# Adding a residual with accumulating DMAs instead of VectorE rows in a split-precision non-local block

## What was changed

ScalarE now computes z * scale + shift from `z_sb` into the row buffer in one activation, as soon as that buffer's earlier store has landed. GpSimd then issues a DMA that adds the row of x from DRAM into the buffer (`accum_op=ALU.add`), and SyncE waits for that DMA and issues the store, at the places of its stream where it loaded x before. VectorE's row operations, the plain loads of x into the rows and ScalarE's DMA issues are gone.

```diff
@@ SyncE
-            def load_res(b, n):
-                slot = n % NFIN
-                if not (isinstance(b, int) and b == 0 and n < NFIN):
-                    sp.wait_ge(out_landed[slot], 16 * (b * (MZ // NFIN) + n // NFIN))
-                sp.dma_start(fin[slot], x_v[b, :, ROWS[n], :]).then_inc(res_landed[slot], 16)
+            def store(b, n):
+                late = isinstance(b, int) and b >= LAST - 1
+                if late and n >= NFIN:
+                    sp.wait_ge(last_landed[n - NFIN], 16 * (b - LAST + 2))
+                elif isinstance(b, int) and b == LAST:
+                    sp.wait_ge(res_landed[n], 16 * b * (MZ // NFIN))
+                else:
+                    sp.wait_ge(res_landed[n % NFIN], 16 * (b * (MZ // NFIN) + n // NFIN) + 16)
+                sp.sem_inc(sp_waited, 1)
+                row = (fin + last_fin)[n if late else n % NFIN]
+                sp.dma_start(out_v[b, :, ROWS[n], :], row).then_inc(out_landed[n % NFIN], 16)
...
                 for q in range(3):
                     load_x(b + 1, 0, q)
-                if first:
-                    sp.wait_ge(rowsum_ready, 1)
-                else:
-                    load_res(b - 1, NFIN)
-                    load_res(b - 1, NFIN + 1)
+                if not first:
+                    store(b - 1, 0)
+                    store(b - 1, 1)
                 load_x(b + 1, 0, 3)
                 if not first:
-                    load_res(b - 1, NFIN + 2)
-                    load_res(b - 1, NFIN + 3)
+                    store(b - 1, 2)
+                    store(b - 1, 3)
                 load_x(b + 1, 1, 0)
                 load_x(b + 1, 1, 1)
-                for n in range(NFIN):
-                    load_res(b, n)
+                if not first:
+                    for n in range(NFIN, MZ):
+                        store(b - 1, n)
                 load_x(b + 1, 1, 2)
                 load_x(b + 1, 1, 3)
@@ ScalarE
             def finish(b, n0, n1):
...
-                    act.wait_ge(fin_scaled, MZ * b + n + 1)
-                    nc.scalar.activation(row, row, ACT.Identity,
-                                         bias=shift_b[:, m:m + 1]).then_inc(fin_done, 1)
-                    if last:
-                        continue
-                    act.wait_ge(fin_done, MZ * b + n + 1)
-                    act.dma_start(out_v[b, :, m, :], row).then_inc(out_landed[n % NFIN], 16)
+                    if n == n0:
+                        act.wait_ge(ab_ready, b + 1)
...
+                    elif isinstance(b, int) and b == LAST:
+                        act.wait_ge(out_landed[n % NFIN], 16 * LAST * (MZ // NFIN))
+                    elif not (isinstance(b, int) and b == 0 and n < NFIN):
+                        act.wait_ge(out_landed[n % NFIN], 16 * (b * (MZ // NFIN) + n // NFIN))
+                    act.sem_inc(act_waited, 1)
+                    nc.scalar.activation(row, z_sb[:, m, :], ACT.Identity, bias=shift_b[:, m:m + 1],
+                                         scale=scale_a[:, m:m + 1]).then_inc(fin_scaled, 1)
@@ VectorE: scale() and all its calls are removed
-                    nc.vector.scalar_tensor_tensor(out=row, in0=z_sb[:, m, :],
-                                                   scalar=scale_a[:, m:m + 1], in1=row,
-                                                   op0=ALU.mult, op1=ALU.add).then_inc(fin_scaled, 1)
@@ GpSimd
+            def add_x(b, n0, n1):
+                late = isinstance(b, int) and b >= LAST - 1
+                for n in range(n0, n1):
+                    row = (fin + last_fin)[n if late else n % NFIN]
+                    pool.wait_ge(fin_scaled, MZ * b + n + 1)
+                    pool.sem_inc(pool_waited, 1)
+                    landed = last_landed[n - NFIN] if late and n >= NFIN else res_landed[n % NFIN]
+                    pool.dma_start(row, x_v[b, :, ROWS[n], :], accum_op=ALU.add).then_inc(landed, 16)
...
             with pool.Fori(1, NB // 2 - 1) as c:
                 channel_factors(2 * c - 1)
+                add_x(2 * c - 1, 0, 4)
                 y_sums(2 * c, 0)
+                add_x(2 * c - 1, 4, MZ)
...
             channel_factors(LAST)
+            add_x(LAST, 0, MZ)
```

More of the change, by code:

```diff
@@ L330, in _ @@
             for b in (LAST - 1, LAST):
[L331 to L345, removed]
+                for n in range(MZ):
+                    store(b, n)
             for slot in range(NFIN):
@@ L663, in finish @@
             def finish(b, n0, n1):
-                last = isinstance(b, int) and b == LAST
                 late = isinstance(b, int) and b >= LAST - 1
@@ L669, in finish @@
                     row = (fin + last_fin)[n if late else n % NFIN]
-                    act.wait_ge(fin_scaled, MZ * b + n + 1)
-                    nc.scalar.activation(row, row, ACT.Identity,
-                                         bias=shift_b[:, m:m + 1]).then_inc(fin_done, 1)
-                    if last:
-                        continue
-                    act.wait_ge(fin_done, MZ * b + n + 1)
-                    act.dma_start(out_v[b, :, m, :], row).then_inc(out_landed[n % NFIN], 16)
+                    if n == n0:
+                        act.wait_ge(ab_ready, b + 1)
+                    if isinstance(b, int) and b == LAST - 1 and n >= NFIN:
+                        if n == NFIN:
+                            act.wait_ge(x_lo_ready, 2 * PAIRS * NB)
+                        elif n == NFIN + 2:
+                            act.wait_ge(y_lo_ready, KZ * STAGES * LAST)
+                    elif isinstance(b, int) and b == LAST:
[5 more added lines that the diff above has]
+                                         scale=scale_a[:, m:m + 1]).then_inc(fin_scaled, 1)
             def az_split(raw, j):
@@ L1096, in body @@
                     variance(b - 1, odd)
-                    scale(b - 1, 0, 2)
                 if not last:
                     split_x(b + 1, 0, 0)
-                if not first:
-                    scale(b - 1, 2, 4)
                 u_to_w(b, 1, odd)
@@ L1107, in body @@
                         y_split(b, 2, k, odd)
-                    scale(b - 1, 4, 5)
                     for k in range(KZ):
                         y_split(b, 1, k, odd)
-                    scale(b - 1, 5, MZ)
                     for k in range(KZ):
@@ L1122, in body @@
                     split_x(b + 1, 0, 2)
-                    if not first:
-                        scale(b - 1, 5, 7)
                     split_x(b + 1, 0, 3)
-                    if not first:
-                        scale(b - 1, 7, MZ)
                     u_to_w(b + 1, 0, 1 - odd)
@@ L1158, in _ @@
             variance(LAST, 0)
-            scale(LAST, 0, MZ)
         @block.gpsimd
@@ L1173, in channel_factors @@
                 if not (isinstance(b, int) and b == 0):
-                    pool.wait_ge(fin_done, MZ * b)
+                    pool.wait_ge(fin_scaled, MZ * b)
                 pool.sem_inc(pool_waited, 1)
@@ L1240, in _ @@
             channel_factors(0)
+            add_x(0, 0, 4)
             y_sums(1, 1)
+            add_x(0, 4, MZ)
             with pool.Fori(1, NB // 2 - 1) as c:
                 channel_factors(2 * c - 1)
+                add_x(2 * c - 1, 0, 4)
                 y_sums(2 * c, 0)
+                add_x(2 * c - 1, 4, MZ)
                 channel_factors(2 * c)
+                add_x(2 * c, 0, 4)
                 y_sums(2 * c + 1, 1)
+                add_x(2 * c, 4, MZ)
             channel_factors(LAST - 2)
+            add_x(LAST - 2, 0, 4)
             y_sums(LAST - 1, 0)
+            add_x(LAST - 2, 4, MZ)
             channel_factors(LAST - 1)
+            add_x(LAST - 1, 0, 4)
             y_sums(LAST, 1)
+            add_x(LAST - 1, 4, MZ)
             pool.wait_ge(y_lo_ready, KZ * (STAGES * LAST + 4))
```

## The computation

```python
# x: (16, 1024, 32, 32) float32; Wt, Wp, Wg: (512, 1024); Wz: (1024, 512)
t = jnp.einsum('oc,bchw->bohw', Wt, x)
p = jnp.einsum('oc,bchw->bohw', Wp, x)
g = jnp.einsum('oc,bchw->bohw', Wg, x)
y = _rbf_kernel(t, p, g)      # att = sum over an image of (powers of p) * g; y = att . (powers of t)
z = jnp.einsum('oc,bchw->bohw', Wz, y)
mu = jnp.mean(z, axis=(1, 2, 3), keepdims=True)
var = jnp.mean((z - mu) ** 2, axis=(1, 2, 3), keepdims=True)
zn = (z - mu) * jax.lax.rsqrt(var + EPS)
zn = zn * gn_w[None, :, None, None] + gn_b[None, :, None, None]
return zn + x                 # the residual add
```

## The kernel as it stood

| what | value |
|---|---|
| time, median of 3 runs | 2722.09 us |
| time of the profiled execution | 2723.58 us |
| its span | 2721.8 us |
| PE / DVE / ACT / POOL busy, share of span | 95% / 73% / 32% / 21% |
| L1008, DVE row operation, 1300 to 2600 us | 112 in 169.6 us |
| one image, PE busy from 2402.50 to 2406.50 us | 0.10 of 4.00 us |
| granted TensorE clock, 2397 to 2402.5, 2406.5 to 2412, 2412 to 2417.5 us | 1.00, 0.69, 1.00 |
| end: L1184 shift_b of the last image, start | 2706.89 us |
| end: last two stores issued by SyncE from | 2716.79 us |
| end: bytes moved per us while the last rows are stored | 402 to 410 GB/s |

### Its profile

One profiled execution on the slowest core, in us unless ns is written; L12 is line 12 of the kernel. 1 busy time (PEld: TensorE's weight loads), 2 busy tenths in 40 slices (PEclk: granted clock), 3 DMA queues, 4 the chain that ended last, 5 costly groups with the idle time before them and its releaser, 6 DMA issues.

```text
span 2721.8 us, 33927 instructions
## 1 busy us (share of the span) xinstructions
PE 2584.7 (95%) x11202; PEld 2123.0 (78%) x11202; DVE 1979.6 (73%) x2789; ACT 878.1 (32%) x1295; POOL 570.6 (21%) x274
## 2 busy tenths in 40 slices
PE   6999999999999999999999999999999999999995
PEld 5778777777877777778888777877787778777784
DVE  8776677777666777776677767776777667776868
ACT  4222222222222222223432443334333433244333
POOL 4321223333212333320110111011100111011102
PEclk8999999999999999999999999999999999999998
DMA  4111111111111111112333443335333443244334
GB/s 155 47 47 62 63 46 62 46 46 46 62 62 47 61 53 49 48 50 93 140 116 104 168 172 130 122 135 181 139 122 124 178 163 124 102 170 170 126 133 159
DMA packets 111385, 280.56 MB, mean 103 GB/s; under 512 B 7840, under 2 KB 7840, under 8 KB 111264
## 3 DMA queue, kind: packets, MB, share of 16 engines
q1 hardware_dynamic: 93984, 216.04, 23.4%
q10 hardware_dynamic: 17280, 62.92, 5.8%
HBM read 211.82 MB, written 67.11 MB: 102 GB/s over the span
## 4 chain that ended last, share of the span: by engine, by line
PE 68%; DVE 13%; issue 10%; ACT 5%; ACTq 1%; DVEq 0%; POOL 0%; POOLq 0%
PE bank_b L355 12%; PE bank_a L355 12%; PE bank_a L356 11%; PE bank_b L356 11%; PE bank_a L357 11%; PE bank_b L357 11%; ACT fin L671 3%; DVE flat_t L810 3%; DVE split_b L792 3%; DVE fin L1008 2%; DVE flat_t L798 1%; DVE y_lo L924 1%; ACTq L676 1%; DVE x_lo L909 1%; ACT x_hi L611 1%
## 5 line engine op out<-in xcount | busy, mean ns | idle before, releaser
L792 DVE TENSOR_TENSOR split_b<-flat_t,split_b 128x512 fp32r<-128x512 f32 x448 | 442.2, 993 | 351.1 <-ACT split_b L535 350.9
L535 ACT CAST split_b<-flat_t 128x512 fp32r<-128x512 f32 x448 | 279.5, 625 | 902.7 <-PE bank_a L357 429.5
L1188 POOL TENSOR_TENSOR flat_t<-flat_t 128x1024 f32<-128x1024 f32 x128 | 349.0, 2736 | 867.0 <-DVE split_b L792 862.7
L355 PE MATMUL bank_b<-split_b,split_a 128*128 128x512 f32 x768 | 301.3, 392 | 28.9 <-DVE split_b L792 28.8
L355 PE MATMUL bank_a<-split_b,split_a 128*128 128x512 f32 x768 | 302.3, 394 | 21.9 <-DVE split_b L792 21.5
L356 PE MATMUL bank_a<-split_b,split_a 128*128 128x512 f32 x768 | 301.1, 392 | 0.0
L357 PE MATMUL bank_a<-split_b,split_a 128*128 128x512 f32 x768 | 301.0, 392 | 0.0
L356 PE MATMUL bank_b<-split_b,split_a 128*128 128x512 f32 x768 | 300.0, 391 | 0.0
L357 PE MATMUL bank_b<-split_b,split_a 128*128 128x512 f32 x768 | 300.0, 391 | 0.0
L1222 POOL TENSOR_TENSOR y_raw<-y_raw 128x1024 f32<-128x1024 f32 x64 | 185.1, 2892 | 297.8 <-DVE y_raw L917 269.1
L924 DVE TENSOR_TENSOR y_lo<-y_raw,y_hi 128x512 fp32r<-128x512 f32 x218 | 181.6, 857 | 88.0 <-ACT y_hi L651 88.0
(11 more groups left out here) (119 smaller groups left out, 5019.6 us busy)
## 6 DMA issues: line engine op xcount, KB each, us to landing
x_raw<-in_x_dram SPq DMA_DIRECT2D x132, 512.0 KB, 3.7
flat_t<-in_x_dram SPq DMA_DIRECT2D x61, 1024.0 KB, 4.9
fin<-in_x_dram SPq DMA_DIRECT2D x120, 512.0 KB, 5.9
out_dram<-fin ACTq DMA_DIRECT2D x116, 512.0 KB, 4.4
flat_t<-in_x_dram SPq DMA_DIRECT2D x4, 512.0 KB, 9.8
flat_t<-in_wpg_t_dram SPq DMA_DIRECT2D x4, 512.0 KB, 10.6
z_sb<-in_wt_t_dram SPq DMA_DIRECT2D x4, 512.0 KB, 4.9
z_sb<-in_wz_t_dram SPq DMA_DIRECT2D x4, 512.0 KB, 6.3
```

The source lines that it names most:

```text
L355: nc.tensor.matmul(bank, hi_w, hi_x, start=first, stop=False, skip_group_check=resumed)
L535: nc.scalar.copy(b_hi[:, k, :], flat_t[:, 4 * B_FROM[j] + k, :]).then_inc(b_hi_ready, 1)
L792: nc.vector.tensor_tensor(b_lo[:, k, :], flat_t[:, 4 * B_FROM[j] + k, :], b_hi[:, k, :].bitcast(FP32), ALU.subtract).then_inc(b_lo_ready, 1)
L1188: nc.gpsimd.tensor_tensor(d, i0, i1, op).then_inc(b_summed, 1)
```

## Timing with the edit

New time over old: 1.0103, so slower.

The kernel takes 2749.19 us (median of 4 runs) against 2722.64 us before on the same chip: a ratio on record of 1.0103 with a 95% interval of 1.0088 to 1.0118 (the two medians alone give 1.0098). It is slower by about 1%, not faster.

A forecast was written before the change was run, and what follows sets the result against it. The prediction took TensorE as the second phase's limit except for one x_lo wait per image. From 2722 us it took 49 us for shorter waits and added 9 us for the end: 2682 us, 8 times in 10 between 2642 and 2760.

The forecast's parts named there:

- That term: End of the run: x and the stores both move after the factors are known, 8.4 MB at 405 GB/s, about 9 us more.
- the forecast gain: Second phase, per image: the fifth row starts 3.6 us earlier; 3.5 us counted in each of fourteen images, 49 us.
- the wait: TensorE's wait for x_lo behind ScalarE's fifth row: 15 waits, 57.2 us together, about 5.5 us each with the lower clock.
- the return of the buffer: ScalarE's fifth row waits for its buffer (first activation, accumulating DMA, store) instead of VectorE's row; free at about 2394.3 us.
- The failed step: Length of the fifth row's buffer return: plain-transfer latencies of 5.9 and 4.4 us, plus 1.5 us for issue and waits.
- The case that the prediction named for the other side: Accumulating DMA over 10 us: ScalarE waits longer, 3 us more in each of 14 images, longer end, about 2775 us; slower 0.31.

## Review

### Why the prediction of a faster kernel was wrong

The main cause of the slower time is the accumulating DMA: a byte that is added keeps a DMA engine busy for about twice as long as one that is copied. On GpSimd's queue 67.12 MB took 12.9% of the engines' time with the addition, and 6.9% when the same DMAs copied instead; with those copies the kernel took 2651.3 us, with the additions 2749.2 us. This acts in two places, and in each something else is needed for it to hurt: at the end, that x can only be moved late, and in every image, that the splits stand behind the row that waits.

- **The end of the run, 21.2 us of the 26.0.** From the last image's factors to the end it takes 36.1 us instead of 14.9, because x is now moved after the factors are known, and 4.19 MB of additions plus 4.19 MB of stores keep the engines busy for 90.8% of the time. With only the last image done in the old way (x loaded in advance, VectorE adding it), the end was 14.9 us again and the kernel took 2729.5 us. The prediction had seen that both now move in the end, but charged 9 us for it: it took the 405 GB/s of stores for the additions too (at that rate 4.2 MB more is 10.4 us, so 9 us was a little short even so). That term was mis-sized: the additions alone need 21.9 us of all 16 engines, twice the 10.8 us of the stores. With plain copies in the place of the additions the end took 27.7 us, so of the 21.2 us some 12.8 us (27.7 - 14.9) come from moving x late, and 8.5 us (36.1 - 27.7) from the addition.
- **The buffer of the fifth row, where the forecast gain was lost.** Eight rows share four buffers, so the fifth row needs the first row's buffer back. The prediction had the wait right: each image lost about 5.5 us because ScalarE's fifth row held up the splits of x and y that stand behind it, until TensorE stood still for want of x_lo (the low part of x) and then ran at a lower granted clock (0.69 for 5.5 us before the change, 0.61 after it). It was right, too, that the change exchanges VectorE's row for the return of the buffer as what that row waits for. The failed step is the length of that return, which the prediction took from the old kernel's median transfers: 5.9 us for the added row, 4.4 us for the store and an estimated 1.5 us for issue and waits, 11.8 us from the end of the first row's activation. It took 16.8 us in the image that was read (2393.2 to 2410.0 us): 7.5 us for the addition, 8.2 us for the store beside the other additions, and 1.1 us for the rest. So both transfers were mis-sized, the store by more (3.8 us) than the addition (1.6 us). The fifth row came 1.3 us later after the first than in the old kernel, TensorE's wait for x_lo rose from 57.2 to 73.2 us, and the period (from one image's factors to the next's) from 88.5 to 89.5 us: 14.0 us lost in fourteen images instead of 49 us won.
- **What the addition did to that return** is shown by the same DMAs as plain copies: the first row's transfer landed in 5.5 us, its store in 6.1 us, and the whole return took 12.7 us in the image that was read, 0.9 us from the forecast 11.8. The period was 83.2 us and the kernel took 2651.3 us. With additions that cost what copies cost, the forecast gain would have come, and more than the 49 us that were counted: 5.3 us in each of fourteen images.
- **That this wait, and no other, ate the gain** was shown by moving the fifth row behind the splits in ScalarE's stream and changing nothing else: the wait for x_lo fell to 1.5 us, the period to 82.7 us, and the kernel took 2654.7 us, 2.5% less than before the change. The buffer came back no sooner; only nothing that TensorE needed stood behind the wait any more. The period fell by 5.8 us against the old kernel, close to the 5.5 us that the prediction put on a wait, so this size was right.
- **Not in the sum: 7.4 us won in the last image,** in which VectorE no longer works on rows between the y splits (62.2 to 54.8 us between the last two factors). TensorE's three waits there of 1.4, 0.9 and 2.5 us, which ended with VectorE's work, are gone; they are 4.8 us of it, and where the rest comes from stays open, as it does for a further 1.9 us won before the first image's factors.
- The sum of the parts is -1.9 + 14.0 - 7.4 + 21.2 = 25.9 us, against 26.0 us between the spans. The case that the prediction named for the other side, an addition of over 10 us, is the one that came: the median over all additions is 10.3 us, though the first of each image, on which the fifth row depends, landed sooner (7.7 us on average). The prediction put 2775 us on it: 3 us more in each image, where 1.0 us was measured.

The Trainium skill, "DMA: Bandwidth & Descriptors", section "Anatomy of one DMA — SWDGE (gpsimd) path", gives a fit of 2.0 us plus the bytes over 436 GB/s for a DMA from GpSimd, by which a row of 524,288 bytes would land in 3.2 us, as an estimate. The runs do not bear it out for this traffic: the plain copies from GpSimd took 5.7 us and the additions 10.3 us, so the measurements decide. The same page of the Trainium skill, section "Issuing engines are not separate DMA queues", states that DMAs of all issuing engines run on the same 16 engines and interleave. The end of this run agrees: the two queues fill 60.8% and 30.0% of the same engines, and the first four stores there take 11.2 us to land beside the additions (median) and 7.9 us beside plain copies.

What stays open is why an addition takes twice the engine's time: the runs show that it does, not what it does with it. Nor is it shown why the stores land later than in the old kernel even beside plain copies (median 7.2 us against 4.4) and with x left out altogether (5.6 us); the change also moved them from ScalarE's queue to SyncE's. Both remedies together, the old way for the last image and the fifth row behind the splits, were not run.

### What to carry to other kernels

A DMA that adds is not a load that computes for free: price it by the engine time of its queue (here 11.8 GB/s for each busy engine, against 22.9 for a copy), and ask what is loaded in advance today and would have to wait for a result tomorrow, above all at the end of the run. When an engine that also feeds others takes over a wait for a buffer, what counts is less how long it waits than what stands behind the wait in its stream: moving one row behind three splits was worth 95 us here, and plain copies, which shorten the wait in the old place, 98 us, of which 8.5 us at the end. Price a chain of transfers by their times under the traffic that the change itself makes, not by the medians of the old kernel: a new slow transfer also slows its neighbours, here the store from 6.1 to 8.2 us.

### What was not expected of the hardware

An accumulating DMA of 512 KB from DRAM into on-chip rows kept the DMA engines busy for 1.9 times as long as a copy with the same packets (12.9% of 16 x 2747.8 us against 6.9% of 16 x 2651.7 us). While additions alone were under way the 16 engines together moved 209 GB/s. GpSimd's issue of one was also longer, 0.86 us against 0.53 us.
